# Self-attention: another order of fills, scores and weighting in TensorE's period

**Trace summary.** One profiled execution on the slowest core, in us unless ns is written; L12 is line 12 of the kernel. 1 busy time (PEld: TensorE's weight loads), 2 busy tenths in 40 slices (PEclk: granted clock), 3 DMA queues, 4 the chain that ended last, 5 costly groups with the idle time before them and its releaser, 6 DMA issues. The chain is left out here.

```text
span 1636.3 us, 29051 instructions
## 1 busy us (share of the span) xinstructions
PE 1432.0 (88%) x9973; PEld 742.1 (45%) x9974; DVE 1167.4 (71%) x1734; ACT 842.9 (52%) x1709; POOL 757.8 (46%) x516
## 2 busy tenths in 40 slices
PE   5996999999999999999768989863599998999996
PEld 3551222222222222222233544432488887888885
DVE  4668999999999999999056777426665655565653
ACT  2332888888888888888614455430123232322221
POOL 1004999999963410021000111010268877888884
PEclk8996999999999999999877899665699999999998
DMA  4568555664636521211145666346623332333331
GB/s 123 193 194 235 140 156 145 170 203 135 175 109 192 136 72 33 86 48 34 78 105 99 165 146 148 77 106 239 232 49 53 56 55 49 56 54 57 54 57 15
DMA packets 134134, 185.20 MB, mean 113 GB/s; under 512 B 30376, under 2 KB 96745, under 8 KB 133531
## 3 DMA queue, kind: packets, MB, share of 16 engines
q1 hardware_dynamic: 102107, 116.54, 27.1%
q0 software_dynamic: 31856, 67.45, 16.3%
q10 hardware_dynamic: 80, 0.03, 0.0%
HBM read 108.31 MB, written 72.54 MB: 111 GB/s over the span
## 5 line engine op out<-in xcount | busy, mean ns | idle before, releaser
L1174 DVE TENSOR_REDUCE sa_half_maxs<-sa_psm 128x2 f32<-128x1024 f32 x512 | 604.0, 1221 | 30.8 <-PE sa_psm L1039 22.7
L1158 ACT ACTIVATE sa_p<-sa_pss 128x512 f32<-128x512 f32 x1024 | 533.0, 604 | 90.7 <-PE sa_pss L1082 90.5
L1082 PE MATMUL sa_pss<-sa_q,sa_k 49*128 49x512 f16 x1024 | 312.2, 385 | 7.6
L2355 ACT ACTIVATE moe_h<-moe_psh,moe_b 128x256 f32<-128x256 f32 x312 | 122.2, 474 | 327.0 <-PE moe_psh L2292 327.0
L1097 PE MATMUL sa_pso<-sa_p,sa_v 128*32 128x512 f32 x2048 | 274.5, 608 | 18.0 <-ACT sa_o L1135 9.4
L1039 PE MATMUL sa_psm<-sa_k,sa_q 48*128 48x512 f16 x1024 | 260.1, 395 | 13.5 <-DVE sa_half_maxs L1174 13.1
L1082 PEld LDWEIGHTS sa_pss<-sa_q,sa_k 49*128 49x128 f16 x1024 | 77.8, 94 | 319.3 <-ACT sa_p L1158 264.2
L1457 POOL TENSOR_TENSOR x_o2T<-x_o2T,x_r2T 128x1024 f32<-128x1024 f32 x8 | 18.8, 2347 | 335.6 <-DMA x_r2T<-dram_ca_recips 335.6
L2290 PE MATMUL moe_psh<-moe_hh,w_high 128*128 128x256 f16 x624 | 170.9, 274 | 0.0
L2291 PE MATMUL moe_psh<-moe_hl,w_high 128*128 128x256 f16 x624 | 170.8, 274 | 0.0
L2292 PE MATMUL moe_psh<-moe_hh,w_low 128*128 128x256 f16 x624 | 170.8, 274 | 0.0
(11 more groups left out here) (209 smaller groups left out, 1936.2 us busy)
## 6 DMA issues: line engine op xcount, KB each, us to landing
sa_w_stage<-in_w POOLq DMA_DIRECT2D x32, 512.0 KB, 5.5
dram_sa_v<-qkv_v_sb SPq DMA_DIRECT2D x8, 1024.0 KB, 5.3
dram_sa_qk_parts<-qkv_part SPq DMA_DIRECT2D x16, 512.0 KB, 6.8
sa_v<-dram_sa_v SPq DMA_DIRECT2D x16, 512.0 KB, 6.1
dram_w_high<-sa_w_high POOLq DMA_DIRECT2D x32, 256.0 KB, 2.8
dram_w_low<-sa_w_low POOLq DMA_DIRECT2D x32, 256.0 KB, 3.4
dram_sa_raw<-sa_o SPq DMA_DIRECT2D x4, 2048.0 KB, 9.8
w_high<-dram_w_high SPq DMA_DIRECT2D x16, 512.0 KB
```

The costliest lines, as they stand in the source:

```text
L1082: pe.matmul(ps_s[place % SBANKS][:], k_st[u][rows, j0 + j, kt * kp:(kt + 1) * kp], q_st[u][rows, j0 + j, half * HALF:(half + 1) * HALF], s ...
L1158: act.activation(probs[n % PSLOTS][h][:], ps_s[place % SBANKS][:], ACT.Exp, scale=float(DH) ** -0.5).then_inc(read, 1)
L1174: dv.tensor_reduce(half_maxs[U % 2][:, at % 2, :, c], ps_m[z][:], AX_X, ALU.max).then_inc(taken, 1)
```

**Timings so far.**

- Time, median of 3 runs: 1643.35 us (1643.28 to 1649.94)
- Profiled execution, from its first to its last instruction (span): 1636.3 us
- TensorE matmul, busy: 1432.0 us, 88%
- VectorE, busy: 1167.4 us, 71%
- ScalarE, busy: 842.9 us, 52%
- GpSimd, busy: 757.8 us, 46%
- VectorE's maxima of the self-attention (512), busy: 604.0 us
- granted TensorE clock, 200 to 720 us: 1.00

**Task.**

```python
def _mha(q_in, kv_in, in_w, in_b, out_w, out_b):
    ...
    scores = jnp.einsum('bhqd,bhkd->bhqk', q, k) / jnp.sqrt(jnp.float32(dh))
    attn = jax.nn.softmax(scores, axis=-1)
    out = jnp.einsum('bhqk,bhkd->bhqd', attn, v)
    out = out.transpose(0, 2, 1, 3).reshape(q_in.shape[0], q_in.shape[1], D)
    return out @ out_w.T + out_b
...
q = _ln(latents, sa_ln_g, sa_ln_b)
x = latents + _mha(q, q, sa_in_w, sa_in_b, sa_out_w, sa_out_b)
```

**Patch.** Before, a period's order on TensorE is: fill, score 0, weighting, (turn), score 1, fill, scores 2 and 3. Now it is: fill, score 0, fill, (turn), scores 1 and 2, weighting, score 3. The programs of the other engines are the same; the copy of the output bank stays behind the third exponential of its period.

```diff
         for n in range(groups * per_group):
             advance(2 * n + lead)
             score(n * HG)
-            if n >= LAG:
-                weigh(n - LAG)
+            advance(2 * n + 1 + lead)
             U, i = divmod(n * HG + 1, UNIT)
             if i == TURN_AT and U + 1 < units:
                 turn(U + 1)
             score(n * HG + 1)
-            advance(2 * n + 1 + lead)
             score(n * HG + 2)
+            if n >= LAG:
+                weigh(n - LAG)
             score(n * HG + 3)
```

**Estimate beforehand.** The prediction took VectorE's maxima to set the self-attention's pace. Of 32 waits of 0.65 us, 20.8 us, it took 17 us to go, giving 1626 us, with 1619 to 1642 us in 8 of 10 cases.

**Effect.** New time over old: 0.9949, so faster.

The changed kernel takes 1634.60 us (median of 13 runs, 1630.34 to 1639.80), the kernel before 1641.87 us (median of 13 runs). The ratio is 0.9949 with a 95% interval of 0.9936 to 0.9962: faster by 0.51%, or 8.4 us of 1641.87 us (6.2 to 10.5 us; the two medians lie 7.3 us apart). The profiled execution of the changed kernel has a span of 1635.9 us and is one of its longer ones (that run took 1637.73 us), while that of the kernel before, 1636.3 us, is one of its shorter ones. So the two spans hardly differ; the self-attention ends 7.5 us earlier (last exponential at 796.31 us, before at 803.85 us, so it lasts to about 800 us and not 750 us), and the phases behind it, which the change doesn't touch, take 839.6 us in place of 832.5 us.

What follows compares the result with a forecast made beforehand.

Steps and rivals of the forecast that it cites:

- VectorE's maxima set the pace of the self-attention: Self-attention: two maxima, about 1.19 us apart back to back, fill a period of 2.39 us; four exponentials keep ScalarE busy 2.06 us.
- the ordinary period stayed at 2.39 us: Ordinary self-attention period: after the change it stays at VectorE's pace, which wants the next first fill at 2.39 us.
- The wait behind the output copy: VectorE's wait for a late fill, once per eight periods: 32 of 0.65 us, 20.8 us; perhaps a tenth of a microsecond stays each time.
- The weighting runs from 0.5 to 1.6 us after the second fill: TensorE's order within a period: weighting from 0.5 to 1.6 us, next first fill ready by about 2.1 us, wanted at 2.39 us.
- The turn now stands close to fills and weighting: Once per block: the turn waits about 1 us for the joined maxima, with both fills and weighting close about it; no separate cost.
- The other side, 1659 us: Weighting and turn delay the next first fill 0.5 us per block beyond the saving, 32 x 0.5 = 16 us; slower: chance 0.11.
- The sum of 17 us: Whole self-attention: of 20.8 us of waits for a fill behind the output copy, 17 us were taken to go.

**Why the prediction had the direction right and the size twice too large.**

The main cause of the outcome: the change moves the weighting behind score 2, so that the copy of the output bank has ended (621.87 us in one unit) when the weighting that needs the bank starts (622.73 us), and the step between weightings there falls from about 3.07 to 2.59 us. The same move puts the turn's bank into the loop that sets the pace, a loop through the three PSUM banks that the scores use in turn: what the turn cost over the pace of 2.39 us grows from 0.28 us to 0.49 us, and the step there is 2.88 us. Units of four heads and half the queries go from 20.06 to 20.12 us to 19.81 us; 0.48 us gained and 0.21 us lost are 0.27 us, and 32 times that is 8.6 us, against 8.4 us measured (ratio 0.9949, 0.9936 to 0.9962). With the weighting moved alone the kernel took 1633.09 us and had these steps to 0.01 us; with the second fill moved alone it took 1700.05 us.

- *VectorE's maxima set the pace of the self-attention, 2 x 1.19 us in a period of 2.39 us.* Wrong for the changed order, and the step from which the rest was sized. With maxima over half the columns (688 ns in place of 1220 ns) the changed kernel kept 2.39 us a period and took 1633.63 us, against 1634.60 us. The pace is a loop of the same length: weighting to score 3 1.00 us, to its exponential 0.42 us, to the freed bank and score 2 0.65 us, to the next weighting 0.32 us. With exponentials shorter by 0.22 us as well the period shrank by 0.21 us. That the ordinary period stayed at 2.39 us, as forecast, was luck: the loop happens to be as long as two maxima. For the old order the loop was read from the trace (weighting, score 1, its exponential, the next score 0, weighting); maxima over half the columns were not tried there, but with the second fill put into that loop the period became 2.61 us with maxima of the same 1220 ns. The Trainium skill, page "Perfetto Trace Analysis", section "Identifying the Most-Contended Engine", takes the engine with the highest occupancy as the one to optimize first, but judges TensorE by its matmul work against its peak and by the busy share of its weight loads. Here the measurement decides otherwise: in the changed kernel from 500 to 600 us VectorE was busy for 95.67 of 100 us (TensorE's matmuls 97.06, its weight loads 20.22, ScalarE 86.44), and nearly halving VectorE's work changed nothing. The Trainium skill, page "Perfetto Trace Analysis", section "Optimization Strategy", says that a gap which repeats on the engine that should be saturated can mean too little SBUF or PSUM for the next tile. The 0.30 us for which score 2's weight load waits for an exponential in every period, with three banks in use, fits that; no run here had a fourth bank.
- *The wait behind the output copy, 0.65 us a unit, goes but for about a tenth of a microsecond.* Right in mechanism, but too much was taken to go: 0.20 us of the step stays. The copy itself delays score 3's exponential, which begins 1.63 us after the weighting (620.14 to 621.77 us) in place of 1.42 us (625.12 to 626.54 us), and a loop without slack never makes that up.
- *The weighting runs from 0.5 to 1.6 us after the second fill, and the next first fill is ready at 2.1 us, 0.3 us ahead of VectorE's need.* Mis-sized: score 2 waits 0.30 us for its bank, so the weighting starts at 0.73 us (626.78 to 627.51 us) and the fill is ready at about 2.33 us (628.51 + 0.60 us, from 626.78 us). With 0.06 us of slack the late steps show at VectorE as waits for a fill of 0.23 us behind the copy and 0.43 us behind the turn.
- *The turn now stands close to fills and weighting*, named, but priced at nothing. This is the term that took back most: 0.49 us in place of 0.28 us a unit (0.21 us at the turn and 0.07 us two steps later). With the turn behind the weighting, so that its bank no longer lies between scores 0 and 2, it cost 0.21 us, units were 19.53 us, and the kernel took 1628.39 us (ratio 0.9913, 0.9878 to 0.9947).
- *The other side, 1659 us: weighting and turn push the next first fill past VectorE's need by 0.5 us a unit beyond what is saved.* The fill did come late behind the turn, by 0.43 us, but that is less than the 0.48 us saved at the copy, and not 0.5 us more.

The sum of 17 us was 0.53 us a unit; measured were 0.27 us, 0.48 us gained and 0.21 us lost.

**What to carry to other kernels.**

An engine that is busy 95% of the time need not set the pace: follow the waits around one period until they close into a loop, add its latencies, and compare with the engine's work; two limits of the same length hide each other, and halving one of them in an experiment tells. In a ring of banks, place every tenant, also one that comes once in eight periods, by which release it makes the next operations wait for. Where a loop has no slack each one-time delay is paid in full, and such delays are best counted as steps of an operation that occurs once a period.

**What the runs showed of the hardware that was not expected.**

A single late join can be dear. In the changed kernel's profiled execution one join of the maxima took 1.95 us, where the median is 0.18 us (8 of the 32 joins took over 0.3 us, in the kernel before 5). TensorE stood still for 1.59 us, and the granted clock from 488 to 492 us was 0.68, a mean of its two levels (2.4 and 1.2 GHz), where it had been 1.00 in the 4 us ahead:

```profile
487.19 1.95 DVE L1182 TENSOR_TENSOR sa_maxs<-sa_half_maxs 128x16 f32<-128x16 f32 x1
...
489.19 0.28 PE L1058 MATMUL sa_pss<-early_ident,sa_maxs 128*16 128x128 f32 x1 [1.59 <-DVE sa_maxs L1182]
...
489.94 1.93 PE L1097 MATMUL sa_pso<-sa_p,sa_v 128*32 128x512 f32 x8
```

```profile
488.00:492.00 4.00, 2.81 (x13) 0.52 (x15) 3.40 (x3) 1.40 (x4) 2.42 (x3) 0.68 0.34 131
```

The first fence is the timeline; the second the busy time by stretch (length, then busy time of TensorE's matmuls, of its weight loads, VectorE, ScalarE and GpSimd, the granted clock, the share of DMA and GB/s). The weighting took 1.93 us in place of 1.06 us, and that unit 22.51 us in place of 19.81 us. What held the join up was not tried.
